# Destination terms of a graph attention kernel spread to the edges by one-hot products instead of scatter and fill scans

### What does this kernel compute?

```python
h = jnp.maximum(_layernorm(x), 0.0)
x = x + h @ W_self.T + b_self + (segment_sum(h[src], dst) / maximum(deg, 1)) @ W_neigh.T
h = jnp.maximum(_layernorm(x), 0.0)
# twice, with W0, al0, ar0, b0 and W1, al1, ar1, b1
z = (h @ W).reshape(n, 4, 64)
el = jnp.sum(z * al, axis=-1)
er = jnp.sum(z * ar, axis=-1)
e = leaky_relu(el[src] + er[dst], 0.2)
ex = exp(e - segment_max(e, dst)[dst])
alpha = ex / segment_sum(ex, dst)[dst]
h = elu(segment_sum(z[src] * alpha[:, :, None], dst) + h + b)
# at the end
out = x + h
```

### Which lines change?

`er` of all nodes is kept in SBUF (`er_nodes`, written by the node stage). In the GAT aggregations, two chunks ahead: VectorE picks for each quad the two node tiles that its edges can touch, times the side flags (`er_windows`); TensorE transposes the 16 one-hots of the chunk (`hot_transposes`); ScalarE copies them to SBUF (`hot_copy`); TensorE multiplies them with the picked `er` into a 64x128 PSUM tile (`er_products`), which ScalarE copies (`er_copy`). The scatters, the positions by counting degrees, the zero fill of the table and `spread_er` go. The accumulator is cleared by GpSimd within the first node stage, and in a short stage `clear_acc` before GAT 1. One-hots have 8 buffers in place of 6, PSUM banks of the quads are 3 in place of 4, the loops are unrolled by 6 chunks in place of 3, the source indices are read from DRAM in place of SBUF.

```diff
-ITER = NCH // SLOTS
+UNROLL = 2 * SLOTS
+ITER = NCH // UNROLL
-ROW = AW + 2 * HEADS
+ROW = AW + HEADS
-SB = 6
-BANKS = 4
+SB = 8
+BANKS = 3
...
 # SyncE, load of a chunk
-                            sp.dma_start(idx[:, k, :], src_t[:, bass.ds(n * CT, CT)]).then_inc(s["idx"][k], 16)
+                            sp.dma_start(idx[:, k, :], src_tab[bass.ds(n, 1), :, :]
+                                         .rearrange("c p t -> (c p) t")).then_inc(s["idx"][k], 16)
-                                sp.dma_start(er[:, k, :], er_rows[bass.ds(n, 1), :, :]
-                                             .rearrange("c h (t p) -> (c h t) p", p=P)).then_inc(s["tables"][k], 16)
...
 # ScalarE
+                        def hot_copy(g, c, q, nth=None):
+                            qn = g.q + QUADS * c + q
+                            act.wait_ge(s["hot_t"], qn + 1)
+                            if nth is None or nth * QUADS + q >= 2:
+                                act.wait_ge(s["er_rows"], qn - 1)
+                            nc.scalar.activation(hotT[:, q % 2, :], turned[q % 2],
+                                                 ACT.Copy).then_inc(s["hot_c"], 1)
+                        def er_copy(n):
+                            act.wait_ge(s["er_rows"], QUADS * n + QUADS)
+                            nc.scalar.activation(er_sb[:, :], er_at, ACT.Copy).then_inc(s["er_copied"], 1)
...
 # TensorE
+                        def hot_transposes(g, c, q, nth=None):
+                            qn = g.q + QUADS * c + q
+                            pe.wait_ge(s["onehot"], qn + 1)
+                            if nth is None or nth * QUADS + q >= 2:
+                                pe.wait_ge(s["hot_c"], qn - 1)
+                            for t in range(QT):
+                                last = T.transpose(turned[q % 2][:, t * P:t * P + P],
+                                                   onehot[:, hot_buf(c, q), t, :], ident[:, :])
+                            last.then_inc(s["hot_t"], 1)
+                        def er_products(g, c, q, nth=None):
+                            qn = g.q + QUADS * c + q
+                            pe.wait_ge(s["hot_c"], qn + 1)
+                            pe.wait_ge(s["er_x"], qn + 1)
+                            if q == 0 and (nth is None or nth >= 1):
+                                pe.wait_ge(s["er_copied"], g.n + c)
+                            for t in range(QT):
+                                i = q * QT + t
+                                last = T.matmul(er_at, er_x[:, i * ROWS:(i + 1) * ROWS], hotT[:, q % 2, t * P:t * P + P],
+                                                start=(i == 0), stop=(i == CT - 1))
+                            last.then_inc(s["er_rows"], 1)
...
 # TensorE, order within a chunk
-                            quad(g, k, 1, nth, (lambda: tile_ends(n + 1)) if more else None)
+                            quad(g, c, 1, nth, (lambda: tile_ends(n + 1)) if more else None)
+                            if ahead:
+                                hot_transposes(g2, c2, 0, nth2)
                             if more:
                                 carry_rows(n + 1)
-                            quad(g, k, 2, nth)
+                            quad(g, c, 2, nth)
+                            if ahead:
+                                hot_transposes(g2, c2, 1, nth2)
+                                er_products(g2, c2, 0, nth2)
-                            quad(g, k, 3, nth, (lambda: w_cols(n + 1)) if more else None)
+                            quad(g, c, 3, nth, (lambda: w_cols(n + 1)) if more else None)
                             if more:
-                                r_cols(k1, n + 1)
+                                r_cols(c1, n + 1)
+                            if ahead:
+                                for q in (2, 3):
+                                    hot_transposes(g2, c2, q, nth2)
+                                    er_products(g2, c2, q - 1, nth2)
+                                er_products(g2, c2, 3, nth2)
...
 # VectorE
+                        def er_windows(g, c, q, nth=None):
+                            n = g.n + c
+                            qn = g.q + QUADS * c + q
+                            base = dve.value_load(base_row[0:1, bass.ds(g.q + QUADS * c + q, 1)],
+                                                  min_val=0, max_val=NT)
+                            if nth is None or nth >= 1:
+                                dve.wait_ge(s["er_rows"], qn - QUADS + 1)
+                            to = er_x[:, :].rearrange("p (i z) -> p i z", i=CT)[:, q * QT:(q + 1) * QT, 0:ROWS:CT]
+                            low = er_low[:, q, :].unsqueeze(1).broadcast_to([P, QT, HEADS])
+                            V.tensor_scalar(er_low[:, q, :], er_nodes[:, bass.ds(base * HEADS, HEADS)],
+                                            side[:, bass.ds(g.q + QUADS * c + q, 1), 0], None,
+                                            ALU.mult).then_inc(s["er_low"], 1)
+                            dve.wait_ge(s["er_low"], qn + 1)
+                            V.scalar_tensor_tensor(out=to, in0=er_nodes[:, bass.ds(base * HEADS + HEADS, HEADS)]
+                                                   .unsqueeze(1).broadcast_to([P, QT, HEADS]),
+                                                   scalar=side[:, bass.ds(g.q + QUADS * c + q, 1), 1],
+                                                   in1=low, op0=ALU.mult, op1=ALU.add).then_inc(s["er_x"], 1)
...
 # VectorE, start of a chunk
+                            if ahead:
+                                for q in range(QUADS):
+                                    er_windows(ga, c, q)
                             if more:
-                                pack_el(g1, k1, n + 1)
+                                pack_el(g1, c1)
...
 # node stages and what follows them
-                                pool.indirect_dma_start(
-                                    er_start, bass.IndirectOffsetOnAxis(ap=pos_stage[:, j:j + 1], axis=0),
-                                    er_stage[:, j, :], None, bounds_check=EPAD - 1,
-                                    oob_is_err=False).then_inc(s["scat"][half], 16)
-        spread_er("fill0")
-        spread_er("fill1")
+        clear_acc()
```

More of the change, by code:

```diff
@@ L20 @@
 from contextlib import ExitStack
+from dataclasses import dataclass
 import concourse.bass as bass
@@ L696, in _, with gather @@
                     def _(pool):
[L697 to L702, removed]
+                        z = at(pool, 0)
+                        def gather(g, c, peeled):
+                            n = g.n + c
+                            k = slot(c)
+                            pool.wait_ge(s["idx"][k], 16 * (g.use + c // SLOTS) + 16)
                             pool.sem_inc(pool_turn, 1)
@@ L714, in gather @@
                                     ).then_inc(s["rows"][k], 16)
[L716 to L722, removed]
+                        for c in range(UNROLL):
+                            gather(z, c, c < SLOTS)
@@ L726, in _ @@
+                        with loop(pool, 1, ITER) as i:
+                            g = at(pool, i)
+                            for c in range(UNROLL):
+                                gather(g, c, False)
+                        for c in range(TAIL):
+                            gather(at(pool, ITER), c, False)
                     @block.scalar
                     def _(act):
[L728 to L736, removed]
+                        z = at(act, 0)
@@ L754, in self_copy, with chunk @@
                             nc.scalar.activation(self_hT, ps_x[:, 0:D], ACT.Copy).then_inc(s["self_cp"], 1)
[L756 to L761, removed]
+                        def chunk(g, c, nth=None, left=2):
+                            n = g.n + c
+                            g2, c2 = step(g, c, 2)
+                            nth2 = None if nth is None else nth + 2
+                            ahead = left >= 2
+                            if gat and left >= 1:
+                                er_copy(g.n + c + 1)
+                            if ahead:
+                                one_hot(g2, c2, 0, nth2)
@@ L771, in _ @@
-                        for q in range(QUADS):
-                            one_hot(0, 0, q, q)
-                        if gat:
-                            weigh(n0)
-                        for k in range(SLOTS):
-                            chunk(0, k, nth=k)
-                        with loop(act, 1, ITER) as g:
-                            for k in range(SLOTS):
-                                chunk(g, k)
-                        for k in range(TAIL):
-                            chunk(ITER, k, more=(k + 1 < TAIL))
+                                    hot_copy(g2, c2, 0, nth2)
@@ new lines, in _ @@
+                        for c in range(2):
+                            for q in range(QUADS):
+                                one_hot(z, c, q, c)
+                                if gat:
```

(108 more changed lines are left out.)

414 lines of the change are left out of this document (189 added, 225 removed).

### What did one profiled run look like?

One profiled execution on the slowest core, in us unless ns is written; L12 is line 12 of the kernel. 1 busy time (PEld: TensorE's weight loads), 2 busy tenths in 40 slices (PEclk: granted clock), 3 DMA queues, 4 the chain that ended last, 5 costly groups with the idle time before them and its releaser, 6 DMA issues. The chain is left out here.

```text
span 7193.7 us, 88088 instructions
## 1 busy us (share of the span) xinstructions
PE 4038.3 (56%) x13789; PEld 2858.5 (40%) x13789; DVE 3605.4 (50%) x10275; ACT 2681.7 (37%) x7073; POOL 4880.1 (68%) x4961
## 2 busy tenths in 40 slices
PE   1255555555556736666666666663666666666650
PEld 0144444444444524444444444442444444444430
DVE  2222212222224536666666666585666666666668
ACT  0433333333332323333333333332333333333334
POOL 1377777777773257777777777665777777777754
PEclk9977777777778967777777777776777777777765
DMA  4544444444444654444444444344444444444436
GB/s 98 170 124 124 124 124 124 124 124 124 124 124 121 194 166 113 113 112 113 112 113 112 113 113 113 89 159 133 113 113 113 113 113 113 113 113 114 113 94 194
DMA packets 540335, 884.59 MB, mean 123 GB/s; under 512 B 154483, under 2 KB 387955, under 8 KB 538541
## 3 DMA queue, kind: packets, MB, share of 16 engines
q0 software_dynamic: 232160, 636.75, 32.8%
q1 hardware_dynamic: 308105, 247.12, 11.7%
HBM read 763.04 MB, written 118.03 MB: 122 GB/s over the span
## 5 line engine op out<-in xcount | busy, mean ns | idle before, releaser
L805 PE MATMUL pair<-slots,onehot 128*128 128x260 f32 (+1 forms) x9408 | 3228.8, 499 | 1159.5 <-DMA slots<-h_tab,idx 1124.9
L711 POOL DMA_INDIRECT slots<-z_tab,idx x3136 | 2987.1, 953 | 960.9 <-issue 947.6
L805 PEld LDWEIGHTS pair<-slots,onehot 128*128 128x128 f32 x9408 | 2222.0, 249 | 1674.8 <-issue 1248.1
L914 DVE SCALAR_TENSOR_TENSOR acc<-pair,side,acc 128x260 f32 (+1 forms) x2352 | 1034.3, 481 | 2250.4 <-PE pair L805 1988.4
L711 POOL DMA_INDIRECT slots<-h_tab,idx x1568 | 1496.7, 955 | 481.6 <-issue 471.4
L739 ACT ACTIVATE onehot<-lanes,negrel 128x128 f32<-128x128 f32 x4704 | 1485.7, 386 | 72.1 <-PEq L628 71.5
L748 ACT ACTIVATE soft<-soft 64x129 f32<-64x129 f32 x196 | 60.8, 310 | 2413.6 <-DVE soft L995 2413.6
L1003 DVE TENSOR_TENSOR slots<-slots,ps_w 128x1040 f32<-128x1040 f32 x784 | 939.4, 1219 | 2.3 <-PE ps_w L852 1.9
L742 ACT ACTIVATE onehot<-onehot,one_c 128x512 f32<-128x512 f32 x1176 | 848.7, 722 | 39.5 <-issue 1.4
L832 PE MATMUL ps_x<-ident,soft 128*64 128x128 f32 x196 | 77.1, 393 | 1203.6 <-DVE soft L939 1203.6
L832 PEld LDWEIGHTS ps_x<-ident,soft 128*64 128x64 f32 x196 | 25.4, 130 | 1291.6 <-issue 1291.6
(11 more groups left out here) (186 smaller groups left out, 3457.3 us busy)
## 6 DMA issues: line engine op xcount, KB each, us to landing
slots<-z_tab,idx POOLq DMA_INDIRECT x3136, 2.8
slots<-x_tab SPq DMA_DIRECT2D x42, 896.0 KB, 6.1
z_tab<-slots SPq DMA_DIRECT2D x28, 938.0 KB
slots<-h_tab,idx POOLq DMA_INDIRECT x1568
hin_tab<-slots SPq DMA_DIRECT2D x28, 896.0 KB, 7.1
slots<-hin_tab SPq DMA_DIRECT2D x28, 896.0 KB, 5.2
h_tab<-slots SPq DMA_DIRECT2D x14, 896.0 KB, 4.9
soft<-h_tab SPq DMA_DIRECT2D x98, 128.0 KB, 3.0
```

What stands on the lines that cost most here:

```text
L711: pool.indirect_dma_start(slots[:, k, t, 0:width], None, table, bass.IndirectOffsetOnAxis(ap=idx[:, k, t:t + 1], axis=0),).then_inc(s["row ...
L805: last = T.matmul(banks[q % BANKS][:, 0:cols_in], onehot[:, b, t, :], slots[:, k, q * QT + t, 0:cols_in], start=(t == 0), stop=(t == QT - 1))
L914: V.scalar_tensor_tensor(out=to, in0=banks[q % BANKS][:, 0:cols_in], scalar=side[:, bass.ds(QUADS * (SLOTS * g + k) + q, 1), w], in1=to, o ...
```

### How long did it take before?

| what | before |
|---|---|
| median of 3 executions | 7200.08 us |
| profiled execution, time / span | 7195.39 us / 7193.7 us |
| busy over the span: GpSimd, TensorE, VectorE, ScalarE | 4880.1, 4038.3, 3605.4, 2681.7 us |
| inside GAT 0, 3100 to 4400 us: GpSimd, TensorE, VectorE, ScalarE busy | 985.8, 845.8, 823.1, 507.1 us |
| same stretch: gathers and other GpSimd instructions, granted clock | 1032, 0.73 |
| TensorE clock and busy time in 2340 to 2560 us (node stage) | 0.92, 162.6 us of 220 |
| the 196 scatters of `er` | 2448.2 to 4926.5 us, 194.9 us busy |

### What was predicted before the run?

It took GpSimd's gathers, 20.1 us per chunk, to bound the GAT aggregations: 7200 us less 140 us saved outside the chunks plus 25 us given back inside gives 7085 us, range 7025 to 7290 us.

### What happened to the run time?

Slower: a run takes 5.8% more time than it did.

The changed kernel took 7618.47 us (median of 4 executions, 7596.17 to 7621.76) against 7197.71 us before in the same comparison: ratio 1.0578, 95% interval 1.0557 to 1.0599. It is slower by 5.8%.

What follows compares the result with a forecast made beforehand.

Steps and rivals of the forecast that it cites:

- GpSimd set the pace before, with 20.1 us per chunk: In the GAT aggregations, GpSimd's gathers set the pace, 20.1 us per chunk of 16, almost never waiting for another engine.
- The room for new work on VectorE, 3.1 us: In each GAT chunk, VectorE waits 3.1 us for landed rows, which was taken as room for new work.
- The gain outside the chunks, 140 us: Outside the GAT chunks, removing the stretches before GAT 0 and GAT 1 and the scatters saves about 140 us together.
- 6 to 7 us of new work on TensorE: Per GAT chunk, 16 transposes and 16 products add 6 to 7 us; faster quads keep TensorE near 17 us.
- Four windows make 4 to 5 us: In VectorE's loop of about 17 us per chunk, four windows' small operations and base loads add 4 to 5 us.
- Less 1 to 2 us of waits for slow quads: In VectorE's loop, a higher TensorE clock takes back 1 to 2 us per chunk, leaving 19.5 to 21 us.
- GpSimd nearly keeps the pace, 25 us given back: In the GAT aggregations, chunks likeliest take 20.1 to 20.3 us, giving back 25 us over 196 chunks.
- The strongest way to end slower: Base loads and waits between TensorE, ScalarE and VectorE make the loop 21.3 us per chunk, ending near 7290 us; slower 0.27.

### Why was the prediction wrong?

It forecast 7085 us; the kernel took 7618.47 us. The main cause: the change put four loads of a base from memory into a register ahead of tiny operations in VectorE's in-order queue. They cost 3.6 us per chunk, and with them VectorE's loop over one chunk rises from 19.5 us, which the 20.1 us of GpSimd's gathers still cover, to 23.1 us. Without the loads the kernel took 7021.28 us; with all of them, but two behind each of the last two long scalings of the chunk before, 7016.02 us.

- GpSimd set the pace before, with 20.1 us per chunk: right for the kernel before. The room for new work on VectorE, 3.1 us, was read rightly, and so was the comparison to make: the new loop against 20.1 us.
- The gain outside the chunks, 140 us: right in size. The stages between the aggregations got shorter by 95.1 and 41.5 us, setup and SAGE by 19.8 us, and the last stage longer by 5.4 us: 151 us net. Of the SAGE part, 12.4 us were not in the sum; there the mean gather fell from 955 to 947 ns.
- 6 to 7 us of new work on TensorE, which stays under the pace: right. Transposes and products are busy for 7.0 us per chunk (150.8 us in 500 us). With the windows (the picks of `er` on VectorE, four per chunk, each with one base load) gone and all transposes and products in place the kernel took 7019.82 us. Without that work, but with the windows, it took 7516.95 us, 101 us less than the changed kernel.
- "Four windows make 4 to 5 us" is the first term that failed. The windows cost 6.0 us per chunk: the loop takes 17.1 us without them and 23.1 us with them. Of this, 5.2 us are seen between the rescaling and the copy of `el`. The loop without the loads, 19.5 us, divides the 6.0 us into 3.6 us for four loads and 2.4 us for eight small operations. The prediction itself took 0.99 us for one load; four of them make 4.0 us and left at most 1 us for the operations. (Its sum is also off at the low end: 17 and 4 less 2 are 19 us, not 19.5.)
- "Less 1 to 2 us of waits for slow quads" is the second term that failed: nothing was given back. With the windows left out the granted clock did rise, from 0.73 to 0.92 in 3100 to 4400 us, and yet the loop took 17.1 us against 17.0 us before (20.1 less 3.1 of waiting for rows). The two groups of VectorE that wait for TensorE, the adds and the scalings, 3500 to 4000 us, in the kernel before:

```profile
L1003 DVE TENSOR_TENSOR slots<-slots,ps_w 128x1040 f32<-128x1040 f32 x100 | 119.8, 1219 | 0.0
L914 DVE SCALAR_TENSOR_TENSOR acc<-pair,side,acc 128x260 f32 x200 | 88.0, 480 | 85.2 <-PE pair L805 54.6 <-issue 30.5
```

and in the changed kernel with the windows left out:

```profile
L1132 DVE TENSOR_TENSOR slots<-slots,ps_w 128x1040 f32<-128x1040 f32 x101 | 121.2, 1221 | 11.3 <-PE ps_w L936 11.3
...
L1016 DVE SCALAR_TENSOR_TENSOR acc<-pair,side,acc 128x260 f32 x202 | 88.8, 480 | 72.5 <-PE pair L863 40.5 <-issue 32.0
```

The wait for quads fell only from 2.2 to 1.6 us per chunk (54.6 and 40.5 us for 25 chunks), so most of it had not been due to the slow clock, and 0.45 us of waiting for the turned weights came new (11.3 us). In the changed kernel itself the two waits are 2.0 and 0.64 us per chunk (43.7 and 14.1 us for 22 chunks). There TensorE still waits 4.0 us per chunk ahead of the transpose of `el` (5.5 us before), and a part of the quads still runs at the half clock: in the traced chunk four matmuls take 1.14 us at a granted clock of 1.00 and the next four 2.10 us at 0.50.

- With both terms as measured, 17.1 and 6.0 us, the loop is 23.1 us, 3 us above 20.1 us. The middle of the predicted terms gave 20 us; about half of the miss lies in each term.
- Where the wait for the weights comes from is not shown. In the traced chunk of the changed kernel the exponent's argument was ready at 3609.81 us, but ScalarE took the exponential at 3611.88 us, behind a one-hot that had waited for a quad. The wait stays without windows (11.3 us for 25 chunks), without base loads (11.0 us for 25) and without the transposes, copies and products (11.3 us for 22), so none of these makes it alone. One-hots are now made two chunks ahead in 8 buffers in place of one chunk ahead in 6, and ScalarE waits 235.9 us in 500 us for quads ahead of them, where it did not wait before: that is the likely cause, and no run tested it.
- "GpSimd nearly keeps the pace, 25 us given back": the GAT aggregations gave back 552 us.
- The strongest way to end slower was named rightly in kind, base loads and waits between engines, but with 21.3 us per chunk and 7290 us it was too small by 1.8 us per chunk, and its chance was too low.

The Trainium skill, page "DMA: Bandwidth & Descriptors", section "Latency and other measured facts", states a floor of about 600 ns for a `tensor_load`, and that the compiler unrolls by four by default to amortize it. The idle time of 0.65 us ahead of a window, and 0.62 us more for a second load, agrees with the figure, if that is the operation behind the base load. Two loads in a row ahead of a short operation were not amortized here (1.27 us); two behind each 1.2 us scaling were.

The runs show TensorE at two speeds: the same eight products took 1.09 us at a granted clock of 1.00, and 1.97 us at 0.50 behind an idle stretch of 5.15 us. The Trainium skill, page "TensorE: Matmul & The Clock Gate", section "What's actually happening", states two clock states, 1.2 and 2.4 GHz, the lower one after idling; these durations agree.

### What carries over to other kernels?

Count a register load from memory in an in-order compute queue as 0.6 us of its own, and place it behind an instruction that is long enough to cover it; then little of it is left (0.2 us for four here, two behind each 1.2 us scaling), while ahead of a 0.25 us operation it is exposed in full. When a change spends an engine's slack, add up the whole loop of that engine, and do not subtract a wait for another engine unless it is shown that this engine will come earlier. A wait is free room only if what is put into it delays nothing that the other engine needs to get there: moving the windows into VectorE's waits made the kernel 135 us slower.

### What did the runs show of the hardware?

- Base loads are serial: one ahead of a window is 0.65 us of idle time, two are 1.27 us. With two behind each of two scalings of 1.2 us, the scalings show no gap between them, and VectorE's loop takes 19.7 us against 19.5 us without any load.
- A load can cost more than its own idle time: 3.6 us per chunk for four, of which 2.6 us are seen ahead of the windows and about 0.6 us as longer waits of VectorE for quads and weights.
- More work on TensorE raised its granted clock: 0.73 before, 0.86 in the changed kernel and 0.92 with the loads behind the scalings, all in 3100 to 4400 us of the span. With 1.3 times the busy time (1104.1 against 845.8 us in that stretch) it did not keep the kernel from GpSimd's pace.
